# Attention scores from q and k kept once in fp32: 32-column slots, 4+4 turns, 32 small matmuls

## The chip, the cores and the metric

One core of one Trainium2 chip runs the whole kernel in one launch. The metric is the device time of one execution in microseconds (us). Lower is better.

## The reference

Two transformer blocks in a row over 32 sequences of 64 tokens with 288 channels. Each block is: layer norm with a per-sequence shift and scale, attention with 16 heads of 18 channels, a gated residual, a second modulated layer norm, an MLP 288 to 1152 to 288 with GELU, and a second gated residual. The shifts, scales and gates come from a small product of the condition vector. In the second block q and k are also normalised per head. The part that matters here:

```python
# layer 0
qkv = y @ qkv_w + qkv_b
scores = jnp.einsum('bhqd,bhkd->bhqk', q, k) / math.sqrt(hd)      # hd = 18, H = 16
attn = jax.nn.softmax(scores, axis=-1)
# layer 1
q = _ln(q, g_q)
k = _ln(k, g_k)
attn = jax.nn.softmax(jnp.einsum('bhqd,bhkd->bhqk', q, k) * HD ** (-0.5), axis=-1)
o = jnp.einsum('bhqk,bhkd->bhqd', attn, v)
```

## The kernel before

The 2048 rows of x stay in SBUF as 16 tiles of 128 rows, each holding two sequences (64 tokens each). The tiles are walked once for layer 0 (tile numbers t = 0 to 15) and once for layer 1 (t = 16 to 31). One step s handles the tiles 2s and 2s+1 in two slots, "a" and "b". `slot_1a` and `slot_1b` are the layer 0 forms and `slot_2a` and `slot_2b` the layer 1 forms; the last step of layer 0 (s = 7) takes `slot_1a` and then `slot_2b`. In a slot the attention of tile t, the q, k and v products of tile t+2, the turning and scores of tile t+1, and a part of the MLP of the pair before are interleaved. Each engine has its own program of the slot, in an order written out by hand, and the engines meet only through semaphores.

Products of accuracy near fp32 are made from fp32r parts. A value is split into a high part (rounded to fp32r by a copy) and a low part (the remainder), and the matmul multiplies high by high, high by low and low by high. For q and k this is done inside the contraction: each head has a slot of 64 columns (`SLOT`) in `qks`. For q the slot holds high, low, high, and for k high, high, low (54 columns of 18 + 18 + 18, the other ten zero). So one matmul over 64 rows gives the three products at once. The steps from the product to the softmax:

- `split_qk` on ScalarE (ACT): four casts of 128x288 write the high parts. `split_qk` on VectorE (DVE): two subtractions write the low parts. In layer 1 the source is the normalised q and k in `qks2`, in layer 0 the PSUM bank of the product.
- `turn_q`, `turn_ka`, `turn_kb` on TensorE (PE): 8 + 4 + 4 transposes of 128x128, each of one pair of heads. `turn_kb` writes over the bank in which the turned q lay, and waits for both copies of it. In layer 0 it stands between the two halves of `pv`.
- `lay_q` on ACT and on DVE: each copies 64 partitions x 1024 elements of turned q into `qT`, so that a pair of heads is a block-diagonal stationary operand. `lay_ka` and `lay_kb` on ACT copy the turned k, 128x512 each, into `kT`.
- `scores(t, i)` on PE, i = 0, 1: eight matmuls each, 128 rows by 128 columns stationary and 64 columns moving. Each gives one pair of heads of one sequence. The two halves signal `scores0` and `scores1`, and in most slots other work of PE stands between them.
- `row_max`, `shift` on DVE and `exp` on ACT, for each half; then `turn_p` on PE, `turned_p` on ACT and `low_p` on DVE give the turned probabilities, and `pv` on PE multiplies them with v. `pv` has matmuls of 64 rows, one for each of the two sequences, in the upper and the lower half of the array's rows.

`normalise` on DVE scales and places the result, `turn_o` and `project` on PE follow. `hidden(s, c)` and `second(s, j, c)` on PE are the chunks of the MLP. `spread_one`, `spread_two` and the gates bring modulation rows to the banks F and B. `head_norm`, `head_var`, `head_norm_end` on DVE and `head_scale` on GpSimd (POOL) are layer 1's norm of the heads. DVE's order at the end of `slot_2a` before, `lay_q` being the copy that the change replaces:

```python
            moments_two(s, back, 0)
            lay_q(t + 1)
            ...
            norm_two(s, back, 0)
            row_max(t + 1, 0)
            shift(t + 1, 0)
            row_max(t + 1, 1)
            shift(t + 1, 1)
```

`modulation(l, m)` at the start is the only place of the kernel that multiplies plain fp32 operands. It makes twelve products of the condition vector, each with 288 moving columns and 96 stationary ones.

## Time and profile before

| what | value |
|---|---|
| time, median of 3 runs | 851.61 us |
| the three runs | 851.61, 851.77, 839.0 us |
| span of the profiled execution | 845.6 us |
| the profiled execution's own time | not given beside its span |
| PE busy | 744.0 us (88%) |
| DVE busy | 621.3 us (73%) |
| ACT busy | 430.0 us (51%) |
| POOL busy | 343.7 us (41%) |
| mean granted TensorE clock | 0.889 of full |

The span runs from the first to the last instruction of the execution. A busy share is an average over stages that differ. Matmuls are pipelined and their ends are modelled, so the time that a run of matmuls takes is read from start to start, not from their durations. A granted clock of 1.00 is 2.4 GHz and one of 0.50 is 1.2 GHz.

### The profile page before, as it was taken

Reading aid. Unit: us, or ns where it says so; the run is one execution under the profiler, and the core shown is the slowest. Engines: PE = TensorE matmul, PEld = TensorE weight load, DVE = VectorE, ACT = ScalarE, POOL = GpSimd, SP = SyncE. Lnnn points to the kernel's source line nnn. Section 1 sums busy time; section 2 is a strip of 40 time slices with the busy share of each in tenths; the row PEclk is TensorE's granted clock in tenths of the full one; section 3 lists DMA queues with packets and bytes.
Section 4 is the critical chain, followed back from the end, with each engine's and each line's share of the span. In section 5 each row is a group of like instructions: output and inputs, shape, how many; then the busy total and the mean of one; then the engine's idle time right before and its main releaser. Section 6 shows DMA issues by size and latency. Waiting matters only on the chain.

```text
span 845.6 us, 19948 instructions
## 1 busy us (share of the span) xinstructions
PE 744.0 (88%) x7227; PEld 661.8 (78%) x7227; DVE 621.3 (73%) x1406; ACT 430.0 (51%) x842; POOL 343.7 (41%) x492
## 2 busy tenths in 40 slices
PE   3965699999999999998678888989899898989787
PEld 2555557999999999988677877979888787879777
DVE  3456545788888888887588787888888788887741
ACT  1243415666667575765265464464645454553622
POOL 4000101524334342515457265473737466483504
PEclk9985559999999999999698795998979797998979
DMA  7140303100000000000020000000000000000000
GB/s 203 66 159 1 96 1 104 39 2 2 0 0 0 0 0 0 0 1 2 2 79 2 1 1 2 16 2 1 14 0 14 0 14 0 14 0 0 16 1 29
DMA packets 11188, 18.62 MB, mean 22 GB/s; under 512 B 2010, under 2 KB 9150, under 8 KB 11140
## 3 DMA queue, kind: packets, MB, share of 16 engines
q1 hardware_dynamic: 11140, 17.98, 6.9%
q8 instruction: 30, 0.49, 0.2%
q14 instruction: 18, 0.15, 0.1%
HBM read 15.59 MB, written 2.36 MB: 21 GB/s over the span
## 4 chain that ended last, share of the span: by engine, by line
PE 67%; DVE 17%; issue 6%; ACT 5%; DMA 2%; POOL 2%; DVEq 1%; SPq 0%; POOLq 0%; ACTq 0%
PE bankM L971 15%; PE bankF L797 11%; PE bankM L956 7%; PE bankB L893 6%; PE bankF L881 5%; PE bankM L813 3%; PE bankB L797 3%; PE bankB L803 3%; PE bankB L919 3%; PE bankB L900 3%; DVE qT L1390 2%; PE bankF L822 2%; PE bankM L966 2%; PE bankF L803 1%; DVE os L1447 1%
## 5 line engine op out<-in xcount | busy, mean ns | idle before, releaser
L956 PE MATMUL bankM<-y2T,W 128*128 128x256 f32 x1008 | 152.6, 293 | 4.4 <-ACT gl L603 4.1
L956 PEld LDWEIGHTS bankM<-y2T,W 128*128 128x128 f32 x1008 | 130.3, 191 | 7.1 <-ACT gl L603 5.5
L370 POOL TENSOR_SCALAR ve<-mv 128x1 f32<-128x1 f32 x64 | 17.9, 280 | 262.4 <-DVE mv L1289 261.2
L395 POOL TENSOR_TENSOR hl<-gl,hh 128x256 fp32r<-128x256 f32 x144 | 109.0, 757 | 12.0
L797 PE MATMUL bankF<-Wqkv,yT 128*128 128x288 f32 x672 | 105.4, 312 | 7.5 <-DVE yT L1325 7.5
L971 PE MATMUL bankM<-W2h,hh 128*128 128x288 f32 x288 | 108.5, 377 | 0.0
L797 PEld LDWEIGHTS bankF<-Wqkv,yT 128*128 128x128 f32 x672 | 98.9, 203 | 8.6 <-issue 8.6
L881 PE MATMUL bankF<-ident,qks 128*128 128x128 f32 x512 | 76.8, 286 | 23.5 <-DVE qks L1379 10.3
L971 PE MATMUL bankM<-W2l,hh 128*128 128x288 f32 x288 | 93.7, 325 | 0.0
L971 PE MATMUL bankM<-W2h,hl 128*128 128x288 f32 x288 | 93.2, 324 | 0.0
L379 POOL TENSOR_TENSOR rq<-s,half 128x32 f32<-128x32 f32 x16 | 89.3, 5582 | 1.3
L393 POOL TENSOR_SCALAR hh<-gl 128x256 fp32r<-128x256 f32 x144 | 63.0, 437 | 52.8 <-issue 40.9
L881 PEld LDWEIGHTS bankF<-ident,qks 128*128 128x128 f32 x512 | 59.9, 146 | 29.8 <-issue 14.7
L893 PEld LDWEIGHTS bankB<-kT,qT 128*128 128x128 f32 x512 | 70.2, 213 | 8.2 <-issue 7.9
L893 PE MATMUL bankB<-kT,qT 128*128 128x64 f32 x512 | 71.7, 291 | 4.2 <-ACT kT L469 3.1
L385 POOL TENSOR_SCALAR v<-vr 128x288 bf16<-128x288 f32 x32 | 14.8, 461 | 140.3 <-DVE vr L1369 120.1
L971 PEld LDWEIGHTS bankM<-W2h,hh 128*128 128x128 f32 x288 | 62.3, 216 | 6.5 <-issue 4.3
L603 ACT ACTIVATE gl<-bankM 128x256 f32<-128x256 f32 x144 | 53.3, 381 | 27.6 <-PE bankM L956 21.9
L971 PEld LDWEIGHTS bankM<-W2l,hh 128*128 128x128 f32 x288 | 62.9, 218 | 0.0
L971 PEld LDWEIGHTS bankM<-W2h,hl 128*128 128x128 f32 x288 | 62.5, 217 | 0.0
L469 ACT ACTIVATE yT<-bankF 128x384 fp32r<-128x384 f32 x32 | 15.7, 491 | 80.6 <-PE bankF L803 80.5
L900 PE MATMUL bankB<-ident,prob 128*128 128x128 f32 x256 | 42.8, 296 | 14.7 <-ACT prob L562 14.5
(133 smaller groups left out, 1600.9 us busy)
## 6 DMA issues: line engine op xcount, KB each, us to landing
rawC<-in_L_cond_w_dram SPq DMA_DIRECT2D x2, 1296.0 KB
X<-in_x_dram SPq DMA_DIRECT2D x4, 576.0 KB, 7.7
rawA<-in_L_cond_w_dram SPq DMA_DIRECT2D x4, 576.0 KB
out_dram<-X SPq DMA_DIRECT2D x16, 144.0 KB, 1.8
X<-in_L_cond_ada_w_dram SPq DMA_DIRECT2D x2, 648.0 KB
rawA<-in_L_cond_w_mod_dram SPq DMA_DIRECT2D x2, 648.0 KB
rawA<-in_L_cond_qkv_w_dram SPq DMA_DIRECT2D x2, 432.0 KB
rawA<-in_L_cond_w_dram SPq DMA_DIRECT2D x6, 144.0 KB
```

The lines of the kernel that those rows point to most:

```text
L379: pool.tensor_tensor(rq[p][:, :], s2[p][:, :], half[:, 0:2 * H], ALU.pow).then_inc(S["qk_rstd"], 1)
L393: pool.tensor_scalar(hh[:, c, :], gl[:, c % 3, :], 1.0, 0.0, ALU.mult, ALU.add).then_inc(h_hi[c], 1)
L395: pool.tensor_tensor(hl[:, c, :], gl[:, c % 3, :], hh[:, c, :].bitcast(F32), ALU.subtract)\
L603: act.activation(gl[:, c % 3, :], bM[:, c % 2, 0:2 * P], ACT.Gelu_apprx_tanh).then_inc(gelu[c], 1)
L797: i = pe.matmul(o, stationary[:, a, :], moving[:, b, cols], start=(n == 0), stop=(n == len(PASSES) - 1), skip_group_check=True)
L803: i = pe.transpose(dst[:, k * P:(k + 1) * P], src[:, k * P:(k + 1) * P], ident[:, :])
L813: pe.matmul(b, cT[:, k, :], ada_row(l, k)[:, c:c + D], start=(k == 0), stop=False)
L881: i = pe.transpose(dst[:, n * P:(n + 1) * P], src[:, a * P:(a + 1) * P], ident[:, :])
L893: last_ = pe.matmul(bB[:, i, c:c + N], qT[:, pair, b, :, :].rearrange("p h q -> p (h q)"), kT[:, pair * P + b * N:pair * P + (b + 1) * N], ...
L900: last_ = pe.transpose(bB[:, i, a * P:(a + 1) * P], halves(prob[:, :])[:, i, a * P:(a + 1) * P], ident[:, :])
L956: i = pe.matmul(bM[:, c % 2, 0:2 * P], W1[:, a, c * P:(c + 1) * P], y2T[:, b, :], start=(n == 0), stop=(n == len(PASSES) - 1))
L971: i = pe.matmul(o, hid[:, c, tile], w[:, c, :], start=False, stop=(c == MC - 1 and w is W2h and hid is hl))
```

## The change

q and k are kept once, as plain fp32, in slots of 32 columns for each head (18 used, the rest zero). Four heads fill the 128 partitions after a transpose, and 16 heads need `CH` = 4 of them.

- ACT's `split_qk` becomes `slot_qk` in layer 0: one copy of 128x576 from the product's banks. In layer 1 it is gone, because `head_norm_end` writes its results for q and k directly into `qks`; before the one for k it waits until the tile before has been turned. DVE's `split_qk` is gone.
- `turn_q`, `turn_ka`, `turn_kb` become `turn_qk` at the place of `turn_q`: four transposes for q into bank F0 and four for k into bank F1. `turn_y` waits for the readers of v instead of for `ka_lay`.
- `lay_q` on ACT copies turned q (128x512) and `lay_k` on DVE copies turned k (128x512), at the places of the two `lay_q`. `lay_ka` and `lay_kb` are gone.
- `scores(t, 0)` and `scores(t, 1)` become one `scores(t)` at the place of the first: 32 matmuls with fp32 operands of 32 rows, 64 stationary and 64 moving columns. Matmul r = 0 to 3 of a group of four takes the rows 32r to 32r+31, and writes the partitions 0 to 63 or 64 to 127 (r even or odd) of bank B0 (r below 2) or B1. The semaphores `scores0` and `scores1` are raised by two of the last four matmuls.
- The order of heads in the halves changes, so `pv` and `normalise` index v and the output in another order. Their instructions stay as many and as large.

```diff
-SLOT = 64
+SLOT = 32
+CH = H * SLOT // P
...
-    qks = sb("qks", [P, 2, H, SLOT], F32R)
-    qT = sb("qT", [P, HP, 2, 2, N], F32R)
-    kT = sb("kT", [P, HP * P], F32R)
+    qks = sb("qks", [P, 2, H, SLOT])
+    qT = sb("qT", [P, CH, P])
+    kT = sb("kT", [P, CH, P])
...
-            cast(qks[:, 0, :, 0:HD], q)
-            cast(qks[:, 0, :, 2 * HD:3 * HD], q)
-            cast(qks[:, 1, :, 0:HD], k)
-            cast(qks[:, 1, :, HD:2 * HD], k, S["qk_h"])
+            act.wait_ge(S["qk_mm"], at(t + 1))
+            cast(qks[:, :, :, 0:HD], bF[:, 0:2, 0:D].rearrange("p a (h d) -> p a h d", h=H), S["qk_set"])
...
-            cast(qT[0:64, :, :, 0, :], flat(bF)[0:64, :].rearrange("p (a b q) -> p a b q", a=HP, b=2), S["q_lay"])
-        def lay_ka(t):
...
-        def lay_kb(t):
...
+            cast(qT[:, :, :], bF[:, 0, :].rearrange("p (c n) -> p c n", c=CH), S["q_lay"])
...
-        def turn_y(t, laid):
+        def turn_y(t):
             pe.wait_ge(S["spread"], at(t + 1))
-            previous(pe, S["ka_lay"], t - 1 + laid)
+            for taken in ("v_r", "v_h"):
+                previous(pe, S[taken], t)
...
-        def turn_q(t, l, entry):
+        def turn_qk(t, l, entry):
             if entry is not None:
                 pe.wait_ge(S["qk_cent"], at(t + 2 - TILES))
             if l:
                 pe.wait_ge(S["mod2_out"], at(t))
-            pe.wait_ge(S["qk_h"], at(t + 1))
-            pe.wait_ge(S["qk_l"], at(t + 1))
-            turn_pairs(0, range(HP), flat(bF), S["q_turned"])
+                pe.wait_ge(S["qk_g"], at(t + 1 - TILES))
+            else:
+                pe.wait_ge(S["qk_set"], at(t + 1))
+            for which, done in enumerate(("q_turned", "k_turned")):
+                src = qks[:, which, :, :].rearrange("p h c -> p (h c)")
+                for c in range(CH):
+                    i = pe.transpose(bF[:, which, c * P:(c + 1) * P], src[:, c * P:(c + 1) * P], ident[:, :])
+                i.then_inc(S[done], 1)
...
-            for a in range(HP // 2):
-                pair = i * HP // 2 + a
+            for c in range(CH):
                 for b in range(2):
-                    c = (2 * a + b) * N
-                    last_ = pe.matmul(bB[:, i, c:c + N], qT[:, pair, b, :, :].rearrange("p h q -> p (h q)"),
-                                      kT[:, pair * P + b * N:pair * P + (b + 1) * N], start=True, stop=True)
-            last_.then_inc(S[f"scores{i}"], 1)
+                    tokens, cols = slice(b * N, (b + 1) * N), slice((2 * c + b) * N, (2 * c + b + 1) * N)
+                    for r in range(4):
+                        rows, out_rows = slice(r * SLOT, (r + 1) * SLOT), slice(r % 2 * N, (r % 2 + 1) * N)
+                        i = pe.matmul(bB[out_rows, r // 2, cols], qT[rows, c, tokens], kT[rows, c, tokens],
+                                      start=True, stop=True, skip_group_check=True)
+                        if c == CH - 1 and b == 1 and r % 2:
+                            i.then_inc(S[f"scores{r // 2}"], 1)
...
             pv(t, 0, 0, mlp)
-            turn_kb(t + 1)
             pv(t, 0, 1, mlp)
-            turn_ka(t + 1, None)
...
+            dve.wait_ge(S["k_turned"], at(t))
+            dve.tensor_tensor(qks[:, 1, :, 0:HD], qks2[p][:, 1, :, :], heads(rq[p])[:, 1, :, :], ALU.mult)
...
-        def lay_q(t):
-            dve.wait_ge(S["q_turned"], at(t + 1))
+        def lay_k(t):
+            dve.wait_ge(S["k_turned"], at(t + 1))
             previous(dve, S["scores1"], t)
-            dve.tensor_copy(qT[64:128, :, :, 1, :], flat(bF)[64:128, :].rearrange("p (a b q) -> p a b q", a=HP, b=2))\
-                .then_inc(S["q_lay2"], 1)
+            dve.tensor_copy(kT[:, :, :], bF[:, 1, :].rearrange("p (c n) -> p c n", c=CH)).then_inc(S["k_lay"], 1)
```

## Rows read from the trace of the kernel before

**Rows 1.** The page's busy time of each engine, share of the span and instructions.

```profile
PE 744.0 (88%) x7227; PEld 661.8 (78%) x7227; DVE 621.3 (73%) x1406; ACT 430.0 (51%) x842; POOL 343.7 (41%) x492
```

**Rows 2.** Stages: length, busy time (instructions) of each engine, granted clock, DMA.

```profile
129.80:382.40 252.60, 245.15 (x2778) 228.43 (x2776) 204.56 (x473) 164.63 (x322) 88.25 (x168) 1.00 0.04 12
...
614.50:662.30 47.80, 44.07 (x446) 39.62 (x445) 39.81 (x93) 24.85 (x51) 26.81 (x33) 0.89 0.02 6
662.30:672.60 10.30, 10.30 (x115) 8.35 (x114) 7.64 (x21) 4.00 (x10) 3.51 (x5) 0.50 0.00 0
```

**Rows 3.** Groups by line and shape: busy us, mean ns, idle time before them.

```profile
L881 PE MATMUL bankF<-ident,qks 128*128 128x128 f32 x512 | 76.8, 286 | 23.5 <-DVE qks L1379 10.3 <-DVE qT L1390 9.4 <-DVE vr L1369 3.1
...
L1407 DVE TENSOR_TENSOR prob<-bankB,mx 128x512 f32<-128x512 f32 x64 | 44.2, 692 | 5.2 <-DVE mx L1401 1.7
...
L1390 DVE CAST qT<-bankF 64x1024 fp32r<-64x1024 f32 x32 | 39.3, 1228 | 1.6 <-PE bankF L881 0.6
...
L813 PE MATMUL bankM<-X,gl 96*96 96x288 f32 x24 | 12.1, 652 | 5.5 <-DMA rawC<-in_L_cond_ada_w_dram 5.5
```

**Rows 4.** PE in order of time, layer 0, a slot_1a: start, us, what.

```profile
262.27 0.63 PE L881 MATMUL bankF<-ident,qks 128*128 128x128 f32 x4 [0.47 <-DVE qT L1390]
262.99 0.24 PE L919 MATMUL bankB<-v,pTh 64*128 64x37 bf16 x6
...
263.59 0.66 PE L881 MATMUL bankF<-ident,qks 128*128 128x128 f32 x4
264.00 1.07 PE L956 MATMUL bankM<-y2T,W 128*128 128x256 f32 x7
```

**Rows 5.** DVE in order of time, the same slot_1a.

```profile
262.15 0.69 DVE L1411 TENSOR_TENSOR pTl<-bankB,pTh 128x512 f16<-128x512 f32 x1
```

**Rows 6.** PE in order of time, layer 0, the slot_1b after it.

```profile
282.48 0.21 PE L919 MATMUL bankB<-v,pTl 64*128 64x37 bf16 x4
283.28 0.24 PE L919 MATMUL bankB<-v,pTh 64*128 64x37 bf16 x6
```

**Rows 7.** PE in order of time, the plain fp32 products at the start.

```profile
42.18 1.13 PE L813 MATMUL bankM<-X,gl 96*96 96x288 f32 x4
43.15 0.65 PE L813 MATMUL bankM<-rawC,gl 96*96 96x288 f32 x2
```

**Rows 8.** Stages of pv alone (L919): length, PE, PEld, granted clock, DMA.

```profile
261.13:261.64 0.51, 0.51 (x40) 0.51 (x40) 1.00 0.00 0
570.41:571.05 0.64, 0.63 (x40) 0.64 (x41) 0.50 0.00 0
```

**Rows 9.** The chain that ended last, in a slot_2a.

```profile
654.39 1.23 DVE qT L1390
```

**Rows 10.** PE in order of time, the same slot_2a.

```profile
653.63 1.08 PE L956 MATMUL bankM<-y2T,W 128*128 128x256 f32 x7
654.55 0.60 PE L881 MATMUL bankF<-ident,qks 128*128 128x128 f32 x4
...
657.30 1.95 PE L893 MATMUL bankB<-kT,qT 128*128 128x64 f32 x16
659.08 0.55 PE L803 MATMUL bankB<-ident,ys 128*128 128x128 f32 x3
660.72 0.65 PE L900 MATMUL bankB<-ident,prob 128*128 128x128 f32 x4 [1.10 <-ACT prob L562]
```

**Rows 11.** DVE in order of time: the first row_max of the same slot_2a.

```profile
658.38 0.69 DVE L1401 TENSOR_REDUCE mx<-bankB 128x8 f32<-128x512 f32 x1 [0.41 <-PE bankB L893]
```

**Rows 12.** DVE in order of time: the first row_max of a slot_2b.

```profile
634.46 0.69 DVE L1401 TENSOR_REDUCE mx<-bankB 128x8 f32<-128x512 f32 x1
```

**Rows 13.** PE in order of time, the same slot_2b.

```profile
631.00 1.21 PE L881 MATMUL bankF<-ident,qks 128*128 128x128 f32 x8
...
632.71 0.29 PE L971 MATMUL bankM<-W2h,hl 128*128 128x288 f32 x1
633.09 1.05 PE L893 MATMUL bankB<-kT,qT 128*128 128x64 f32 x8
```

159 lines of the change are left out of this document (41 added, 118 removed).

## The prediction

> **What bounds the kernel now.** I read the page's first part, then the busy time by stages, then PE in order of time with DVE beside it. PE is busy for 88% of the span [rows 1], but that is a mean over two regimes. In layer 0, from 129.8 to 382.4 us, PE is busy for 245.15 of 252.60 us at full clock [rows 2]: there the time is PE's work, and what is taken from PE is gained. In layer 1 a pair of tiles takes about 48 us; PE is busy for 44.07 of 47.80 us, DVE for 39.81, and the granted clock is 0.89, because one stretch of 10.3 us in each pair runs at 0.50 [rows 2], which is 1.2 GHz. That stretch begins just after PE has stood still for 1.10 us at the first turn of the probabilities [rows 10]. The chain of waits shows why it stood: behind the copy of q on DVE [rows 9] come the last turns, the scores, row_max, shift and exp. So in slot_2a a gain has to be a gain of that chain, and PE's saved work alone buys nothing there.
>
> **Turns and casts.** Sixteen transposes a tile become eight. Four of the removed ones, in layer 0, stand from 263.59 to 264.00, so 0.41 us for four [rows 4], and the eight from 631.00 on in a slot_2b [rows 13] are at least twice that. The turns also sat idle for 23.5 us in total before their start [rows 3]. ACT's four casts and DVE's two subtractions go. They lie under PE's work in steady state, so I cost their removal at nothing; what hides them is the product and MLP work on PE, and without that cover they would give a further 0.8 us a tile on DVE (two of 288 elements, at 0.69 us for 512, [rows 3]). The new single cast of layer 0 and the strided results of `head_norm_end` replace operations of the same count or more: nothing.
>
> **The copy of turned k on DVE.** Before, DVE copies 64 x 1024 elements in 1.23 us [rows 3]. Now it copies 128 x 512. No such fp32 copy is in the trace; the nearest row with 512 elements read from PSUM is the subtraction of 0.69 us [rows 3]. As bounds I take 0.60 and 1.23 (no gain), and 0.69 as value: 0.54 us less in front of everything behind it on DVE. Queued behind it are `low_p` of the second half in layer 0, and `head_var`, `norm_two` and `row_max` in slot_2a.
>
> **Layer 0, slot_1a.** `pv`'s second half starts at 262.99 [rows 4], just behind `low_p` on DVE, which ran 262.15 to 262.84 right behind the 1.23 us copy [rows 3, 5]. With a copy of 0.69 us it starts 0.54 us earlier; the four transposes that stood between the halves, with 0.47 us of waiting ahead of them [rows 4], vanish into this. The four after `pv` give 0.41. Together 0.95 us.
>
> **Layer 0, slot_1b.** From the last matmuls of the first half, at 282.48, to the second half, at 283.28, pass 0.80 us [rows 6], of which I keep 0.03, because DVE would be ready: 0.77. The four transposes after it give another 0.40. Together 1.17 us.
>
> **The scores, the disputed price.** Before, sixteen matmuls take 1.78 us, 657.30 to 659.08 [rows 10], or 111 ns each. Now there are 32 with plain fp32 operands. The only such products are at the start: twelve calls on `X` leave 24 records [rows 3], so each call runs as two passes with a weight load each, and a record with 288 moving columns takes 0.97/4 = 0.243 us at full clock [rows 7], two cycles for each column. For 64 moving columns that is 54 ns, and a weight load of 64 columns of four bytes should be as long (128 columns limit the old matmuls to 111 ns). So a call is two records of 54 ns, 64 records in all: 3.46 us if nothing overlaps. How much overlaps? `pv` uses two row groups of 64 rows, alternating; at 1.2 GHz its 40 records take 0.64 us [rows 8], 16 ns each, where one record alone needs about 36.5 columns / 1.2 GHz = 30 ns of streaming. Two row groups do run at once. But in the new order the two passes of one call follow each other in the same row group, and matmuls start in program order, so the second pass of a call can share its time only with the first pass of the next. That leaves 54 ns a call, 32 x 54 = 1.73 us. The bounds are 64 x 12.6 ns = 0.81 us (the spacing of `pv` at full clock, 0.51/40, [rows 8]) and 3.46 us. I take 1.73, because the argument from order is the only one that both rows support. Going into and out of a split array costs something as well: the second half of `pv` starts at 262.99 and takes 0.51 us, to 263.50, and the next work starts at 263.59 [rows 4, 8], so I put each side at 0.09 us, 0.18 in all. Scores: 1.91 against 1.70 to 1.78, a loss of 0.2 us a slot in layer 0.
>
> The Trainium skill speaks against this point, in "TensorEngine Tiling (Array Packing)", section "Gotcha 1: PSUM Pressure": different row tiles cannot access the same PSUM bank simultaneously. Here rows 0-31 and 32-63 write bank B0, on different partitions. No row shows such a pair. The sum by this rule is the second rival.
>
> **Layer 1, slot_2a.** After the change: turns end at 653.63 [rows 10], two chunks of the MLP follow, at 0.92 us (653.63 to 654.55, [rows 10]) or a little less each, until about 655.4, both copies are done by 655.1 (654.39 + 0.69, [rows 9]), and the scores run from about 655.45 to 657.2. The first half signals only at the end now, because both halves end in the last four matmuls. With the 0.2 us that the half takes to reach DVE before (657.30 + 8 x 0.111 = 658.19, against 658.38), row_max starts at 657.4 where it started at 658.38 [rows 11]. DVE itself was ready at 657.97 (it waited 0.41), now at 657.43. Gain 0.9 us, and the rest of the chain moves with it. PE's idle time after the scores grows from 1.10 us by some 0.6.
>
> **Layer 1, slot_2b.** The first row_max starts at 634.46 without waiting [rows 12], behind DVE's own work, and the scores at 633.09 [rows 13]. PE's last work before them started at 632.71 and takes 0.13 us at full clock (288 columns at one cycle each, 0.12), so 0.25 us were a wait for the copies. With eight turns less (0.82 us) the scores run from about 632.1 to 633.85, row_max can start at 634.05, and DVE is ready at 633.9. Gain 0.4 us, although PE saves 1 us.
>
> **The sum.** Layer 0: seven slots 1a at 0.95 - 0.2 = 0.75 (5.2 us) and six full-rate slots 1b at 0.97 (5.8 us). Layer 1: eight slots 2a at 0.9 (7.2 us), eight slots 2b at 0.4 (3.2 us). For the first three tiles, partly at half clock and behind weight work, I take 3 us, between 0 and 4.9 (three tiles, eight transposes each at up to 0.2 us). Total 24.4 us. The span was 845.6; two of the three runs took 851.6 and 851.8, 6 us more, so I add 6 (a run of 839.0 lies under this span and is another kind). 845.6 - 24.4 + 6 = 827.2 us, against the median of 851.61. With the other bounds of the copy and the first tiles the forecast's own range is 818 to 837.
>
> **Rivals.**
>
> 1. *Full overlap of the four row groups.* Scores cost 0.81 + 0.18 us, 0.9 less than forecast. Layer 0 gains it in 13 slots, 12 us; in layer 1 DVE's readiness leaves nothing of it. 815 us. For it speaks that `pv`'s pairs are truly parallel [rows 8]; against it the two passes of a call in one row group. The Trainium skill, "TensorE: Matmul & The Clock Gate", section "Part 3: Packing small matmuls — row/col tiling", has tiles of different row groups start about 4 ns apart; that would be this case.
>
> 2. *Bank sharing.* If row groups that write the same bank take turns, every second junction costs 54 ns: 16 x 54 = 0.86 us a tile. 13 slots of layer 0 give back 11 us, 16 of layer 1 give back 13 us (row_max waits for the last scores there), three early tiles 3 us. 827 + 27 = 854 us, no change.
>
> 3. *Serial scores, the slower side.* If passes of different row groups don't overlap at all, the scores cost 3.46 + 0.18, 1.73 us more than forecast: in layer 0 13 x 1.73 = 22 us, in layer 1 16 x 1.73 = 28 us, early 5 us. 882 us. The change loses as soon as the scores cost over 0.8 us more than I forecast, since then the 24 us are gone (24/32). Against it speaks [rows 8].
>
> 4. *The chain in layer 1 doesn't move or the clock falls more often.* If the copy on DVE costs 1.23 as before, 29 x 0.54 is lost less what PE gives: about 12 us, 839 us. If the longer rest after the scores in slot_2a (1.10 us grows by 0.6) lengthens the stretch at 0.50 from 10.3 us [rows 2] by a third, 8 x 1.7 = 14 us, 841 us.
>
> That the change doesn't do what it says would show as still 64-column slots or 16 turns; from the code I give it nothing.
>
> **Chances.** Forecast 0.50, full overlap 0.13, bank sharing 0.15, serial 0.08, rival 4 0.14. 2% is about what a measurement of this kernel can tell from no change: 834.6 and 868.6 are the bounds. Faster: 0.47 + 0.13 + a little of rival 4 (0.03) = 0.63; slower: 0.09; same: 0.28. The range runs from 810 (full overlap with some to spare) to 855 (bank sharing, at 854), and leaves out the serial case and the tails.
>
> **What would show it.** 256 records of turns for q and k where 512 were. Score records: 2048, if each call is two. A score phase of about 1.9 us a tile from its first start to the next work; about 1.0 means rival 1, 2.8 rival 2, 3.6 rival 3. DVE's copy at about 0.69 us. A pair of tiles 1.7 us shorter in layer 0 and 1.3 us shorter in layer 1, with one stretch at 0.50 in each pair of layer 1 and none in layer 0. In slot_2a, PE's idle time ahead of the first turn of probabilities at about 1.7 us. The prediction is wrong if the scores cost another price, or if clearing the chain of slot_2a moves the clock's low stretch.

## Result, and the profile after

The changed kernel takes 799.67 us in the median of four runs (799.0 to 802.98), the kernel before in the same session 850.95: a ratio of 0.950, with a 95% interval of 0.945 to 0.955. In two later sessions it took 800.17 us against 847.12 (0.9435, 0.9357 to 0.9513) and 801.84 against 850.25 (0.9455, 0.9415 to 0.9495). The forecast, 827.2 us with a range of 810 to 855, had the sign right and the size wrong: 51 us were gained and 24 forecast. The profiled execution took 802.98 us around a span of 801.2.

The page's busy times, as in [rows 1]: PE has 58 us less to do, ACT 78, DVE 51, and POOL only 3.

```profile
PE 685.6 (86%) x8507; PEld 596.3 (74%) x8507; DVE 570.6 (71%) x1340; ACT 351.6 (44%) x666; POOL 340.8 (43%) x492
```

The stages, as in [rows 2]: the full-clock stretch of layer 0, then one pair of layer 1, counted from one fall of the clock to the next, and the stretch at half clock that follows it.

```profile
134.40:359.70 225.30, 218.17 (x3155) 201.62 (x3154) 177.89 (x434) 131.88 (x246) 88.59 (x168) 1.00 0.02 7
581.60:625.90 44.30, 39.66 (x525) 34.97 (x525) 36.59 (x89) 19.28 (x38) 26.04 (x33) 0.92 0.02 7
625.90:632.80 6.90, 6.16 (x98) 4.51 (x97) 5.77 (x13) 3.07 (x6) 5.18 (x5) 0.51 0.00 0
```

A pair of layer 1 tiles repeats every 44.3 us where it did every 47.8, and its stretch at half clock is 6.9 us long where it was 10.3. The groups, as in [rows 3]: 256 turns with 0.9 us of idle ahead of them (512 and 23.5 before), DVE's copy at 687 ns, and 2048 records of scores as foreseen. The waits of the first MLP product for a Gelu (L913) grew from 4.1 us in total to 7.6.

```profile
L835 PE MATMUL bankF<-ident,qks 128*128 128x128 f32 x256 | 34.2, 278 | 0.9 <-ACT qks L469 0.9
...
L1318 DVE COPY kT<-bankF 128x512 f32<-128x512 f32 x32 | 22.0, 687 | 2.5 <-PE bankF L835 1.9
...
L848 PE MATMUL bankB<-kT,qT 32*64 32x64 f32 x2048 | 39.1, 227 | 2.6 <-issue 2.6
```

PE in order of time in a `slot_1a`, the like of [rows 4]. From the start of the scores to the next work pass 289.13 - 288.04 = 1.09 us; the forecast had 1.91. `pv`'s two halves now follow each other without a turn between them (the last group of the second starts at 284.49), and behind them stands a wait that the forecast did not have, 0.63 us for a Gelu.

```profile
284.49 0.22 PE L876 MATMUL bankB<-v,pTl 64*128 64x37 bf16 x4
285.33 1.11 PE L913 MATMUL bankM<-y2T,W 128*128 128x256 f32 x7 [0.63 <-ACT gl L585]
...
288.04 1.16 PE L848 MATMUL bankB<-kT,qT 32*64 32x64 f32 x64
289.13 0.62 PE L913 MATMUL bankM<-y2T,W 128*128 128x256 f32 x3
```

ACT in the same slot: the Gelu is late because a table load stands between the q copy and it.

```profile
282.99 0.59 ACT L469 ACTIVATE qT<-bankF 128x512 f32<-128x512 f32 x1
283.60 1.28 ACT L585 ACT_TABLE_LOAD   x1
284.89 0.66 ACT L585 ACTIVATE gl<-bankM 128x256 f32<-128x256 f32 x2
```

PE in a `slot_2a`, the like of [rows 10]. PE idles 1.13, 1.51 and 0.74 us (before: none, 1.10 and 0.72), and the clock falls at 625.90.

```profile
620.93 1.16 PE L848 MATMUL bankB<-kT,qT 32*64 32x64 f32 x64
623.23 0.55 PE L771 MATMUL bankB<-ident,ys 128*128 128x128 f32 x3 [1.13 <-DVE ys L1242]
625.28 0.66 PE L856 MATMUL bankB<-ident,prob 128*128 128x128 f32 x4 [1.51 <-ACT prob L544]
626.67 1.11 PE L856 MATMUL bankB<-ident,prob 128*128 128x128 f32 x4 [0.74 <-ACT prob L544]
```

DVE there, the like of [rows 11]. `row_max` at 623.09 no longer waits for the scores, but for DVE's own second norm, which had waited for POOL.

```profile
621.96 0.58 DVE L1240 SCALAR_TENSOR_TENSOR ys<-ys,rs,mod 128x288 f32<-128x288 f32 x1 [0.53 <-POOL rs L372]
622.57 0.60 DVE L1242 COPY ys<-ys 128x64 f32<-128x64 f32 x1
623.09 0.68 DVE L1328 TENSOR_REDUCE mx<-bankB 128x8 f32<-128x512 f32 x1
```

The start of the kernel has no rows ahead of the prediction. First PE before (scores of tile 0 and 1 at 51.85 and 70.35, turns of tile 1 at 63.14 and 65.61, `project` of tile 0 at 74.34), then PE after.

```profile
51.85 3.60 PE L893 MATMUL bankB<-kT,qT 128*128 128x64 f32 x16
55.27 3.40 PE L797 MATMUL bankF<-Wqkv,yT 128*128 128x288 f32 x14
...
63.14 1.06 PE L881 MATMUL bankF<-ident,qks 128*128 128x128 f32 x8 [2.52 <-DVE qks L1379]
...
65.61 1.09 PE L881 MATMUL bankF<-ident,qks 128*128 128x128 f32 x4 [0.81 <-DVE qT L1390]
...
70.35 3.63 PE L893 MATMUL bankB<-kT,qT 128*128 128x64 f32 x16
73.79 0.90 PE L803 MATMUL bankF<-ident,ys 128*128 128x128 f32 x3
74.34 1.07 PE L797 MATMUL bankB<-Wout,oT 128*128 128x288 f32 x3
```

```profile
50.80 1.99 PE L848 MATMUL bankB<-kT,qT 32*64 32x64 f32 x64
52.71 3.55 PE L765 MATMUL bankF<-Wqkv,yT 128*128 128x288 f32 x14
...
59.11 1.09 PE L835 MATMUL bankF<-ident,qks 128*128 128x128 f32 x8 [0.90 <-ACT qks L469]
...
68.20 1.04 PE L765 MATMUL bankB<-Wout,oT 128*128 128x288 f32 x6 [0.77 <-DVE oT L1264]
```

At half clock the old scores take 3.4 us a tile (55.27 - 51.85, and 73.79 - 70.35) and the new ones 1.9 (52.71 - 50.80); `project` of tile 0 follows the first scores after 22.5 us before and 17.4 after.

For the experiments I use one measure by stages: the start of the last of `project`'s seven matmuls of each tile, from the trace of each kernel's profiled execution. The column before the span is the time that the granted clock stood at half between the tiles 19 and 31. In us:

| kernel | to tile 2 | tiles 2 to 13 | 13 to 19 | 19 to 31 | of it at half clock | span |
|---|---|---|---|---|---|---|
| before | 153.6 | 214.2 | 165.4 | 283.6 | 64.9 | 845.6 |
| after | 143.8 | 203.4 | 159.3 | 265.9 | 47.8 | 801.2 |
| after, again | 146.3 | 203.6 | 157.2 | 265.8 | 51.2 | 801.7 |
| after, third | 142.3 | 203.7 | 159.5 | 264.0 | 47.8 | 798.3 |
| e1 rows outer | 156.5 | 226.1 | 169.0 | 284.9 | 75.1 | 865.3 |
| e2 turns twice | 151.6 | 213.0 | 156.1 | 279.1 | 62.7 | 828.7 |
| e11 price | 148.3 | 210.9 | 161.0 | 271.0 | 54.6 | 820.0 |
| e3 copy twice | 150.7 | 202.6 | 161.8 | 276.0 | 68.3 | 819.9 |
| e4 split, layer 0 | 144.6 | 202.5 | 160.1 | 264.0 | 47.8 | 800.0 |
| e4 split, layer 1 | 143.9 | 203.3 | 157.8 | 264.4 | 47.8 | 798.2 |
| e8 before, filled | 153.2 | 214.3 | 163.3 | 267.8 | 3.4 | 827.4 |
| e7 after, filled | 146.1 | 203.3 | 153.4 | 264.9 | 20.5 | 796.5 |
| e12 price, filled | 148.7 | 211.0 | 155.2 | 261.4 | 3.4 | 805.1 |
| e9 copy twice, filled | 149.0 | 202.4 | 156.2 | 264.7 | 6.8 | 801.1 |

The stages of one kernel agree to 0.3 us in layer 0 and to 2 us in layer 1 between executions, and to 4 us at the start. The gain of 44.4 us lies 9.8 at the start, 10.8 in layer 0, 6.1 in the change-over and 17.7 in layer 1.

Layer 1 needs a finer measure. In each slot I take the time from the start of DVE's first sum over the heads (`s` from bank F) to the start of the last turn of the probabilities: this is the chain through copy, scores and softmax. In `slot_2a` I also take the time from there to the start of `turn_o`, which holds `pv` and MLP work and, in the kernel before and the changed one, most of the stretch at half clock. Means over the five `slot_2a` and four `slot_2b` with the sums of the tiles 22 to 30, in us:

| kernel | chain of `slot_2a` | from there to `turn_o` | chain of `slot_2b` |
|---|---|---|---|
| before | 11.75 | 10.17 | 11.34 |
| after | 10.88 | 8.54 | 10.29 |
| e2 turns twice | 10.93 | 9.90 | 11.08 |
| e11 price | 10.88 | 9.15 | 10.70 |
| e3 copy twice | 10.93 | 9.83 | 10.89 |
| e8 before, filled | 11.76 | 7.51 | 11.34 |
| e7 after, filled | 10.90 | 9.16 | 10.29 |
| e12 price, filled | 10.89 | 8.21 | 10.70 |
| e9 copy twice, filled | 10.94 | 8.07 | 10.88 |
| e10 table, filled | 10.88 | 9.43 | 10.29 |
| e13 | 10.39 | 10.90 | 10.29 |
| e14 | 9.90 | 9.96 | 10.29 |

The chains hardly vary between the pairs of one kernel. The middle column does: where the stretch at half clock differs from pair to pair, it ranges over up to 2 us (7.9 to 9.9 in e7). A pair, by the same sums, took 47.95 us before and 44.60 after: of the 3.35 us, the chain of `slot_2a` gave 0.87, the way to `turn_o` 1.6 and the chain of `slot_2b` 1.05.

### The profile page after: what moved, and what is told of

Its sections match the earlier page's. It is cut to its first block, busy times and chain, and to the rows that moved or that the text cites. A ratio compares the mean times of both kernels' runs of the same rounds, so it can differ in the third digit from the quotient of the medians.

```text
span 801.2 us, 21956 instructions
## 1 busy us (share of the span) xinstructions
PE 685.6 (86%) x8507; PEld 596.3 (74%) x8507; DVE 570.6 (71%) x1340; ACT 351.6 (44%) x666; POOL 340.8 (43%) x492
## 4 chain that ended last, share of the span: by engine, by line
PE 43%; DVE 15%; issue 8%; ACT 5%; POOL 5%; DVEq 0%; POOLq 0%; ACTq 0%
PE bankM L928 11%; PE bankF L765 9%; PE bankM L913 6%; PE bankB L856 3%; PE bankB L765 2%; PE bankB L771 2%; PE bankB L876 2%; DVE prob L1334 2%; PE bankF L790 2%; DVE mx L1328 2%; DVE ys L1240 2%; PE bankB L848 1%; DVE os L1374 1%; PE bankM L923 1%; POOL rq L379 1%
## 5 line engine op out<-in xcount | busy, mean ns | idle before, releaser
L913 PE MATMUL bankM<-y2T,W 128*128 128x256 f32 x1008 | 154.3, 297 | 8.4 <-ACT gl L585 7.6
L913 PEld LDWEIGHTS bankM<-y2T,W 128*128 128x128 f32 x1008 | 132.8, 195 | 12.1 <-ACT gl L585 10.0
L765 PEld LDWEIGHTS bankF<-Wqkv,yT 128*128 128x128 f32 x672 | 97.3, 199 | 11.0 <-issue 10.8
L928 PE MATMUL bankM<-W2h,hh 128*128 128x288 f32 x288 | 103.9, 361 | 0.0
L928 PE MATMUL bankM<-W2l,hh 128*128 128x288 f32 x288 | 90.7, 315 | 0.0
L928 PE MATMUL bankM<-W2h,hl 128*128 128x288 f32 x288 | 90.2, 313 | 0.0
L928 PEld LDWEIGHTS bankM<-W2h,hh 128*128 128x128 f32 x288 | 59.3, 206 | 6.7 <-issue 3.0
L928 PEld LDWEIGHTS bankM<-W2l,hh 128*128 128x128 f32 x288 | 60.0, 208 | 0.0
L544 ACT ACTIVATE prob<-prob 128x512 f32<-128x512 f32 x64 | 40.1, 629 | 36.5 <-DVE prob L1334 36.4
L1338 DVE TENSOR_TENSOR pTl<-bankB,pTh 128x512 f16<-128x512 f32 x64 | 43.8, 686 | 13.7 <-ACT pTh L469 11.2
L876 PEld LDWEIGHTS bankB<-v,pTh 64*128 64x128 f16 x1536 | 36.2, 97 | 22.4 <-issue 19.1
L856 PEld LDWEIGHTS bankB<-ident,prob 128*128 128x128 f32 x256 | 32.2, 153 | 26.9 <-ACT prob L544 26.9
L876 PE MATMUL bankB<-v,pTh 64*128 64x36 bf16 (+1 forms) x1536 | 41.5, 182 | 12.3 <-DVE pTl L1338 12.1
```

Of the source, the lines that this page charges most:

```text
L544: act.activation(halves(prob[:, :])[:, i, :], halves(prob[:, :])[:, i, :], ACT.Exp, scale=SCALE)\
L765: i = pe.matmul(o, stationary[:, a, :], moving[:, b, cols], start=(n == 0), stop=(n == len(PASSES) - 1), skip_group_check=True)
L856: last_ = pe.transpose(bB[:, i, a * P:(a + 1) * P], halves(prob[:, :])[:, i, a * P:(a + 1) * P], ident[:, :])
L876: last_ = pe.matmul(bB[:, 2 if b else i, c:c + w], p[rows, a, :], v[rows, pair, :], start=(n == 0), stop=(n == 4), skip_group_check=True)
L913: i = pe.matmul(bM[:, c % 2, 0:2 * P], W1[:, a, c * P:(c + 1) * P], y2T[:, b, :], start=(n == 0), stop=(n == len(PASSES) - 1))
L928: i = pe.matmul(o, hid[:, c, tile], w[:, c, :], start=False, stop=(c == MC - 1 and w is W2h and hid is hl))
```

## Experiments

The first five edit one thing of the changed kernel each. The ratios are to the kernel before in the same session.

**The order of the score matmuls.** e1 puts the row group in the outermost loop, e5 the batch inside the row group.

```diff
-            for c in range(CH):
-                for b in range(2):
...
-                    for r in range(4):
+            for r in range(4):
+                for c in range(CH):
+                    for b in range(2):
```

> Edit: the 32 score matmuls of a tile are issued with the row group in the outermost loop, so that eight in a row use the same 32 rows of the array; nothing else changes. Theory A (neighbours in different row groups overlap, and that is why a tile's scores take 1.1 us and not the 1.9 of the forecast): without neighbours to share with, each of the 64 records runs alone at about 54 ns, 64 x 0.054 = 3.46 us a tile, 2.4 us more; with most of it on the path in 32 tiles the time goes to 860 to 880. Rival B (a 32-row matmul of 64 columns is simply cheap, whatever the order): 800, within 2%. Rival C (the machine can look a few instructions ahead and overlaps some of them): between, 820 to 845.

```diff
             for c in range(CH):
-                for b in range(2):
...
-                    for r in range(4):
+                for r in range(4):
+                    for b in range(2):
```

> Edit: the score matmuls go through the row groups in pairs, the two batches of one row group in a row (order c, r, b in place of c, b, r); 32 matmuls as before. With the row group outermost a tile's scores took 3.3 us on the path and the time was 870. Theory A (the engine overlaps only work that stands next to each other and sits in different row groups, and the two passes of a matmul count as neighbours of the same group): four records in a row share a group, and only the last of them can overlap the first of the next, so some 3 us, 855. Theory B (each row group has a queue of its own, and the four drain side by side whatever the near order): 1.1 us, 800. The measured spacing of the records decides between them as well: near 50 ns in A, near 15 in B.

e1: 870.21 us, ratio 1.030 (1.022 to 1.039): slower than the kernel before. e5: 801.06 us, 0.9436 (0.9389 to 0.9483). The scores of one tile on PE and the work behind them, first e1, then e5:

```profile
294.73 3.40 PE L848 MATMUL bankB<-kT,qT 32*64 32x64 f32 x64
298.06 0.55 PE L771 MATMUL bankF<-ident,ys 128*128 128x128 f32 x3
```

```profile
292.32 1.30 PE L848 MATMUL bankB<-kT,qT 32*64 32x64 f32 x64
293.55 0.62 PE L913 MATMUL bankM<-y2T,W 128*128 128x256 f32 x3
```

From start to next work: 3.33 us with sixteen records of a row group in a row (52 ns a record), 1.23 with four in a row (19 ns), 1.09 with two (17 ns). So the overlap of row groups is what makes the scores cheap, and it doesn't ask for neighbours in different groups: e5's theory A is wrong, and B's 1.1 us is right to 0.14 us. Of the 2.24 us that a tile's scores cost more in e1, nearly all is paid in layer 0 (22.7 us in eleven tiles, 2.06 each) and less in layer 1 (19.0 us in twelve). The medians differ by 70 us (870.21 against 799.67) and the spans of the profiled executions by 64, so that the sum 2.24 x 32 = 72 comes so close is in part luck.

**More work on PE: turns, and the scores at the forecast's price.**

```diff
-                for c in range(CH):
+                for c in (*range(CH), *range(CH)):
```

> Edit: each of the eight transposes of q and k is issued twice in a row into the same place, 16 a tile as in the kernel before. Theory (the turns lie on the path in all 32 tiles, at the price of the forecast, 0.41 us for four at the full clock and 0.82 for eight): 0.82 x 32 = 26 us, 826. Rival (in layer 0 they are behind other work of the PE queue, and only the chain of the first slot of layer 1 pays): 0.9 x 8 = 7, 807.

```diff
             previous(pe, S["onormed"], t)
+            for k in range(8):
+                pe.transpose(bB[:, 1, k % CH * P:(k % CH + 1) * P], ident[:, :], ident[:, :])
```

> Edit to the changed kernel: eight turns of the identity (0.82 us at the full clock) ahead of the 32 score matmuls of every tile, their output overwritten by the scores, so that a tile's scores take the 1.91 us of the forecast. Theory (the price of the scores is the one term that was wrong, all else of the sum holds): 826, within 4. Rival (the forecast's gain of the rest was wrong too): 812 or less if the scores are covered in one of the layers, 838 or more if not.

e2: 825.68 us, 0.9764 (0.9691 to 0.9837). e11: 822.18 us, 0.967 (0.961 to 0.973). Both came out at the time of their theory. 0.82 us of PE a tile cost 22 to 26 us between the medians (neither ran in a session with the unedited changed kernel, and by the ratios to the kernel before it is 14 to 28), and with the forecast's price of the scores the span is 820.0, where the forecast's sum gave 845.6 - 24.4 = 821.2. The stages say where e11's 18.8 us of span stand: 4.5 at the start, 7.5 in layer 0, 1.7, and 5.1 in layer 1.

The sum agrees, its parts don't. Against the kernel before, e11 gained 5.3 us at the start, 3.3 in the eleven tiles of layer 0, 4.4 in the change-over and 12.6 between tiles 19 and 31. The forecast has 3, 9.5, 4.1 and 7.8 for these. Layer 0 gave 6 us less, layer 1 5 and the start 2 us more, and that these cancel is luck. Nor are e2's turns paid as the same 0.8 us everywhere: 0.87 a tile in layer 0, nothing in the chain of `slot_2a`, 0.79 in that of `slot_2b`, and 1.4 a pair on the way to `turn_o`, where e2 stands longer at half clock.

**The copy on DVE.**

```diff
+            dve.tensor_copy(dump[:, :, :], bF[:, 1, :].rearrange("p (c n) -> p c n", c=CH))
             dve.tensor_copy(kT[:, :, :], bF[:, 1, :].rearrange("p (c n) -> p c n", c=CH)).then_inc(S["k_lay"], 1)
```

> Edit: VectorE copies the turned k a second time into a scratch tile ahead of the copy that the scores wait for, so that its part between turn and scores takes 1.37 us in place of 0.69, as one copy of the kernel before did (1.23). Theory (the copy is bare only in the first slot of a layer 1 pair, eight times, and partly in the second; in layer 0 the v matmuls cover it): 0.69 x 8 = 5.5, 805, at most 811 if the second slot pays as well. Rival (VectorE is the engine that sets the pace in all of layer 1 and much of layer 0, so its every instruction counts): 0.69 x 32 = 22, 822.

819.92 us, 0.968 (0.960 to 0.976). The rival's number, but not by its reason: layer 0 pays nothing (202.6 us against 203.4), layer 1 10 us and the start 7. The theory is wrong in its place too: the chain of `slot_2a` takes 10.93 us in place of 10.88, so the copy is covered there, and it is `slot_2b` that pays for it, 10.89 in place of 10.29. The two parts of a pair, and DVE's wait for turned o:

```profile
637.70:682.10 44.40, 40.52 (x521) 36.04 (x521) 35.82 (x86) 18.16 (x36) 24.05 (x33) 0.88 0.02 7
682.10:695.80 13.70, 12.49 (x122) 10.14 (x123) 9.88 (x25) 4.25 (x9) 6.74 (x5) 0.50 0.00 0
```

```profile
696.26 0.42 DVE L1264 TENSOR_TENSOR oT<-bankB,oT 128x256 fp32r<-128x256 f32 x1 [2.08 <-ACT oT L470]
```

In this pair the stretch at half clock has doubled to 13.7 us, and now DVE waits 2.08 us for o to be turned where it waited 0.60 in the changed kernel: the MLP chunks in front of `turn_o`, which stood at full clock from 632.8 us on in the changed kernel, are all inside the stretch here.

**The casts and subtractions.** Their results go to scratch tiles and are not used; the turns wait for them.

```diff
+            q, k = (bF[:, a, 0:D].rearrange("p (h d) -> p h d", h=H) for a in range(2))
+            shadow(q, k, None, None)          # ACT: two casts of 288 beside the real one of 576
...
+                shadow(t + 2, 0)              # DVE: two subtractions of 288, at split_qk's place
...
+                pe.wait_ge(S["sc_l"], at(t + 1))
```

> Edit: in layer 0 alone, ScalarE makes two further casts of 288 elements and VectorE two subtractions of 288 elements into scratch tiles at the places where the kernel before split q and k, and the turns wait for them; their results are not used. Theory (the split was bare in the first tiles, where nothing stands between the q and k product and the turns, and covered afterwards): 5 to 8 us, all of it by tile 2; 806. Rival of the forecast (the split cost nothing anywhere): 800. Rival (it cost in every tile of layer 0 because ScalarE or VectorE is late there): 1.1 to 1.6 us x 16, 818 to 825.

> Edit: the split of q and k put back in layer 1 alone: ScalarE makes four casts of 288 elements and VectorE two subtractions of 288 into scratch tiles at their old places, and the turns wait for them; the results are not used. Theory (the forecast's: covered on ScalarE, and VectorE's two subtractions are 0.8 us of the engine that sets the pace of the first slot of a pair, so partly paid): 0.4 to 0.8 us a tile, 7 to 13 us, 807 to 813. Rival (they delay the turns, the turn of the second slot above all, and the low-clock stretch grows back from 6.8 to 10.2 us a pair): 2.5 to 3 us a pair, 22 us, 822. Rival (nothing): 800.

Layer 0: 803.88 us, 0.9513 (0.9436 to 0.9589). Layer 1 (four casts, two subtractions): 802.85 us, 0.9471 (0.9426 to 0.9516). Neither can be told from the changed kernel (the 7 to 13 us of layer 1's theory don't show either), and no stage is longer than in the changed kernel's own three executions by more than 0.6 us. My theory for layer 0 (5 to 8 us at the start) fell. It looked well founded: the wait of 7.25 us for the subtraction ahead of the turns of tile 2 had gone from the trace. e4 brings it back, and shows why it was worth 1.1 us: first e4's rows, then those of the changed kernel.

```profile
89.69 1.94 PE L851 MATMUL bankF<-ident,qks 128*128 128x128 f32 x8 [7.21 <-DVE lo L1335]
...
99.21 2.23 PE L796 MATMUL bankM<-rawA,gl 96*96 96x288 f32 x4 [1.92 <-DMA rawC<-in_L_cond_w_mod_dram]
...
113.14 1.98 PE L864 MATMUL bankB<-kT,qT 32*64 32x64 f32 x64
```

```profile
82.10 1.09 PE L835 MATMUL bankF<-ident,qks 128*128 128x128 f32 x8
88.69 0.42 PE L790 MATMUL bankB<-mods,sel 96*128 96x288 bf16 x1 [5.50 <-DVE y2T L1264]
...
98.14 2.23 PE L781 MATMUL bankM<-rawA,gl 96*96 96x288 f32 x4 [3.34 <-DMA rawC<-in_L_cond_w_mod_dram]
...
112.08 1.98 PE L848 MATMUL bankB<-kT,qT 32*64 32x64 f32 x64
```

PE's turns stand 7.6 us earlier in the changed kernel, but behind them it waits 5.50 us for the same busy DVE and 3.34 us for a transfer. The next scores come 1.06 us earlier.

**The clock in layer 1.** The filler turns the identity where PE idled in `slot_2a`. Its output is not read. The numbers of turns are 10, 14 and 6 in e7 and e9, 2, 14 and 6 in e12, and 12 and 6 in e8, whose kernel had no idle ahead of `turn_y2`.

```diff
             scores(t + 1)
+            idle_turns(10)
             turn_y2(t)
+            idle_turns(14)
             turn_p(t + 1, 0)
+            idle_turns(6)
             turn_p(t + 1, 1)
```

> Edit: in the first slot of each layer 1 pair TensorE turns the identity 10 times after the scores, 14 times between turn_y2 and the first turn of the probabilities and 6 times between the two turns of these, where it idled for 1.13, 1.51 and 0.74 us in the changed kernel; the output is overwritten unread. Theory (the clock falls to half after each of these idles, for 6.8 us a pair, and half of such a stretch is lost; what the change gave beyond its instructions in layer 1 is this stretch getting shorter): with the idle filled the low-clock stretch is gone or shorter, up to 3.4 us a pair back, 780 to 792. Rival (the low clock has another cause, and the filler only adds work to the path): 800 to 812.

> Edit to the kernel before: in the first slot of each layer 1 pair TensorE turns the identity 12 times between turn_y2 and the first turn of the probabilities and 6 times between the two, where it idled 1.10 and 0.72 us; the output is not read. In the changed kernel the like of it took 55 us off the time at the half clock and only 2 off the time. Theory (in the kernel before the low-clock stretch of 10.3 us a pair reaches into work that the second slot waits for, the second layer of the MLP and turn_o, so here it was paid; what the change won in that stretch is what the filler wins here): 1 to 1.8 us a pair, 836 to 842 against 847. Rival (the low clock costs nothing in the kernel before either, and the gain of the second slot has another source): 847. Rival (full gain of the clock, half of 10.3 us a pair): 812.

> Edit: the k copy made twice, as in the run that gave 820, and the filler turns in the first slot of layer 1 besides. In that run the low-clock stretch had grown from 6.8 to 10.2 or 13.7 us a pair and VectorE waited 2.08 us for turned o in place of 0.60. Theory (the copy itself costs about 0.7 us in the first slot only, and the rest of its 20 us is the longer low-clock stretch): with the filler 805 to 809. Rival (VectorE's time is paid in both slots, the clock has no part in it): 818 to 822.

> Edit: the eight turns of the run before, and the filler turns (2, 14, 6) in the first slot of each layer 1 pair, so that TensorE does not idle there. Theory (one gain: in layer 1 the 0.8 us a tile is paid mostly through a longer low-clock stretch, and with the clock kept up the chain there hides half of it): 26 us less the 8 to 12 that layer 1 pays through the clock, 812 to 816. Rival (two gains: the price is paid in full at any clock): 824.

e7: 798.3 us, 0.941 (0.936 to 0.946); e8, the kernel before with the filler: 827.51 us, 0.975 (0.969 to 0.982); e9: 800.88 us, 0.942 (0.937 to 0.948); e12: 808.72 us, 0.952 (0.946 to 0.958). PE of e7 in that place is without idle, and the work behind it stays at full clock in this pair. The last line is the start of `pv`'s second half, 5 us later:

```profile
618.84 1.31 PE L856 MATMUL bankF<-ident 128*128 128x128 f32 x10
620.08 0.55 PE L771 MATMUL bankB<-ident,ys 128*128 128x128 f32 x3
620.46 1.69 PE L856 MATMUL bankF<-ident 128*128 128x128 f32 x14
622.13 0.66 PE L861 MATMUL bankB<-ident,prob 128*128 128x128 f32 x4
622.62 0.82 PE L856 MATMUL bankF<-ident 128*128 128x128 f32 x6
623.53 0.66 PE L861 MATMUL bankB<-ident,prob 128*128 128x128 f32 x4
...
628.50 0.24 PE L881 MATMUL bankB<-v,pTh 64*128 64x37 bf16 x6 [1.63 <-DVE pTl L1346]
```

One pair of layer 1 in e8, then in e12: the clock is 1.00 throughout.

```profile
599.90:645.30 45.40, 42.33 (x467) 38.81 (x466) 40.03 (x93) 24.85 (x50) 27.16 (x33) 1.00 0.02 6
```

```profile
620.40:664.70 44.30, 41.29 (x567) 37.55 (x564) 36.71 (x90) 19.49 (x38) 26.75 (x33) 1.00 0.02 7
```

Filler wins 20 us in the kernel before (847.5 to 827.5, in one session) and 2 in the changed one (800.2 to 798.3, within the noise). e8's theory had the place right and the size too small (836 to 842 expected); e7's gave 780 to 792 and is wrong, and e9 and e12 came out 4 and 3 us under the lower ends of theirs. (For the gain at half clock that e8's text gives as 55 us, the traces have 93.8 against 41.3 us after 390 us, so 52.)

Two things hold e7 back. Its clock still fell in some pairs: 20.5 us at half between tiles 19 and 31, where e8 and e12 have 3.4. And once the turns are on time, `pv`'s second half waits 1.63 us for the low parts of the probabilities. DVE makes these behind the scaling of q and k, which had itself waited 0.53 us for `rq`, an operation of 5.44 us on POOL. The same wait of 1.63 us stands in every full pair of e9, e10 and e12; e8 has up to 0.95 us there, and the kernel before and the changed kernel none: PE arrives later there, at half clock. So behind `slot_2a` another chain, of POOL and DVE, takes over as soon as PE is on time.

The copy and the scores' price, at a clock near 1.00: e9 takes 264.7 us between tiles 19 and 31 where e3 took 276.0, and e12 261.4 where e11 took 271.0, while in layer 0 the price costs as much as without the filler (7.7 us). They are not free in layer 1: the chain of `slot_2b` grows by 0.59 us with the second copy and by 0.41 with the price, with filler and without. The totals hide this beside e7's 264.9, because e7 stood at half clock for longer. The rest of what these edits cost in layer 1 without filler, some 6.5 of the 10.1 us of e3 and half of the 5.1 of e11, went with a longer stretch at half clock.

**Towards a faster kernel.** e6 loads the Gelu table where ACT idled; e10 adds filler (6, 12, 6); e13 is e6 with filler (0, 12, 6) and POOL's two instructions for the second norm moved ahead of `hidden(s, 6)`; e14 also puts `row_max`, `shift` and `exp` ahead of the rest of that norm and `turn_y2` behind the turned probabilities, with filler (16, 6); e15 is e6 with filler (2, 14, 6) and e11's eight turns in layer 1 alone.

```diff
+            if mlp is not None:
+                load_gelu()          # one-element Gelu on ACT, first in slot_1a
             gate_one(t)
```

> Edit to the changed kernel: a one-element Gelu activation on ScalarE at the start of the first slot of each layer 0 pair that has MLP work, so that the 1.28 us table load stands in ScalarE's idle of 1.32 us there and not between the q copy and the first Gelu. Theory (since the change, the third MLP matmul group of this slot waits 0.80 us for a Gelu that came late because of this load; that wait ate part of what the scores gave in layer 0): the wait goes, 0.6 to 0.8 us in seven pairs, 795. Rival (TensorE waits for the next thing at once, a Gelu or copy after it): 800.

> Edit to the changed kernel: the early Gelu table load and filler turns (6, 12, 6) together. Theory (the two stand in different layers, so what each gives adds up: about 4 to 5 us and 2 us): 793. Rival (neither gives anything that can be measured): 800.

> Edit to the changed kernel: early Gelu table load, filler turns (0, 12, 6), and GpSimd's two small instructions for the second norm put ahead of its seventh MLP split in the first slot of layer 1, where VectorE waited 0.53 us for them just before the maxima of the scores. Theory (that wait stands on the chain to the turned probabilities): 0.5 us in eight slots on top of the 793 of the run without it, 789. Rival (the maxima wait for the scores themselves as soon as the wait is gone): 793.

> Edit to the last one: in the first slot of layer 1 VectorE takes maxima and subtractions of the scores ahead of the second half of the second norm, ScalarE the exponentials ahead of y2's cast, and TensorE turns y2 last, with 16 and 6 filler turns. Theory (the first slot of layer 1 ends with the chain scores, maximum, subtraction, exponential, turn, and these start 1.1 us after they could): 0.8 to 1.1 us in eight slots, 781 to 784. Rival (y2, now later, holds up gate and pv of the second slot by as much): 789 to 793.

> Edit to the changed kernel: early Gelu table load in layer 0; in layer 1 alone eight turns of the identity ahead of every tile's scores and, in the first slot of a pair, 2, 14 and 6 after them. Theory (in layer 1 a chain off TensorE sets the pair, so these 0.8 us cost nothing there and keep the clock up; layer 0 gains 0.7 us a pair by the table): a pair of layer 1 44.3 us without a low-clock stretch, a pair of layer 0 36.5, and 786 to 790 against 800. Rival (the eight turns are paid in layer 1 once layer 0 no longer is late): 796 to 802.

The changed kernel itself ran beside the second batch and beside e15:

> The changed kernel once more, unedited, as the measure for the other runs of this call. Every theory: 800, within 0.5%.

> The changed kernel unedited, as the measure for the run beside it: 800, within 0.5%.

ACT in e6: the load stands ahead of the gate, and the Gelu follows the q copy at once.

```profile
277.55 1.28 ACT L554 ACT_TABLE_LOAD   x1
...
281.08 0.59 ACT L469 ACTIVATE qT<-bankF 128x512 f32<-128x512 f32 x1
281.56 0.67 ACT L589 ACTIVATE gl<-bankM 128x256 f32<-128x256 f32 x2
```

e6 gives 3.5 us in layer 0 (tiles 2 to 13 in 199.9 us, 203.4 without it), as its theory had it, but its time was 800.62 us, 0.942 (0.935 to 0.949): its profiled execution lost 1.7 us again between tiles 19 and 31 and stood at half clock for 54.6 us there, where the changed kernel has 47.8. e10 took 793.18 us, 0.933 (0.927 to 0.939), as its theory said. e13 took 804.02 us, 0.944 (0.938 to 0.950), where 789 or 793 was expected, and e14 798.75 us, 0.939 (0.934 to 0.944), neither the 781 to 784 of its theory nor its rival's 789 to 793.

Both edits did shorten the chain that they aimed at: 10.88 us in e10, 10.39 in e13, 0.49 less as its theory had it, and 9.90 in e14, another 0.49 where 0.8 to 1.1 were expected. But the way from there to `turn_o` grew. In e13 `pv`'s second half now waits 2.8 us, not 1.6, for a DVE that waits 1.7 us for POOL (DVE first, then PE):

```profile
630.30 0.65 DVE L1307 TENSOR_TENSOR shared<-shared,rq 128x288 f32<-128x288 f32 x1 [1.72 <-POOL rq L379]
...
632.96 0.28 PE L887 MATMUL bankB<-v,pTh 64*128 64x37 bf16 x6 [2.81 <-DVE pTl L1352]
```

In e14 that wait is 1.3 us in most pairs; what else lengthened the way to `turn_o` was not traced. Nor were e13's order of POOL and its smaller filler told apart. An earlier softmax alone buys little here.

e15 took 792.1 us, 0.9325 (0.928 to 0.937), against 0.9455 (0.9415 to 0.9495) for the changed kernel in the same session: 1.4% faster than it and the fastest of all, tied with e10, but short of its theory's 786 to 790. Its gain stands in layer 0 (199.8 us) and the change-over (154.0); between tiles 19 and 31 it took 264.0 us, as the changed kernel did beside it.

## Why the prediction was wrong

**The step that failed is the price of the scores**: "the second pass of a call can share its time only with the first pass of the next", and so 1.73 + 0.18 us. Measured are 1.09 us to the next work, 0.82 less. The bounds held: the forecast had 0.81 + 0.18 for full overlap, and 3.46 + 0.18 for serial records against 3.33 in e1. The value between them was taken by an argument on order that no row showed, while the row that did exist, `pv`'s 0.51/40 = 12.8 ns a record [rows 8] (the prediction has 12.6), pointed at full overlap. That argument is refuted by e5. e11 puts the forecast's price back and costs 18.8 us of the 20 us by which the span was missed (801.2 against 821.2). So this one term is most of the miss; that e11's total also meets the forecast's is luck in part, since other errors of 2 to 6 us cancel in it. Bank sharing (rival 2) is refuted as well: the four row groups write two banks, so had those of one bank taken turns, two records at most would run at a time, and 64 of 54 ns would take 1.73 us and not 1.09. The Trainium skill's rule in "TensorEngine Tiling (Array Packing)", section "Gotcha 1: PSUM Pressure", does not show here for tiles on different partitions of a bank, and the measurement decides.

**Why rival 1, with the right price, gave 815 and not 800.** It let layer 1 gain nothing from cheaper scores, because DVE would not be ready. For the chain of `slot_2a` that is so (10.88 us with either price); in `slot_2b` 0.41 us a pair were to be had. And layer 1 did not run at full clock. The forecast saw the stretch of 10.3 us at 0.50 [rows 2] and took it for given ("one stretch at 0.50 in each pair"), and where it priced the stretch (rival 4) it let it only grow. It shrank to 6.9 us. Between tiles 19 and 31 the gain was 17.7 us where six pairs at 1.3 us had been forecast, 7.8, and 1.6 us of the 3.35 a pair stand on the way to `turn_o`. With filler in both kernels 2.9 us of the 17.7 are left by e7, whose clock still fell, and 6.4 by e12, which has e8's clock and the dearer scores. That is the second term missing: work that PE does at half clock and for which others wait. Why the stretch shrinks, though PE idles longer ahead of it (1.13 + 1.51 + 0.74 us against 1.10 + 0.72), stays open; shown is only that it vanishes when the idle is filled, and grows when work is added (e2, e3, e11).

**Point by point.** 
- Turns: 0.41 us for four, and paid on the path. e2 pays 25.5 us for eight in 32 tiles, 0.80 each, which is right as a mean; in `slot_2a` they are paid only on the way to `turn_o`.
- Casts and subtractions at nothing: right, by both e4 runs to within their intervals of 0.5 to 0.8%.
- The copy on DVE at 0.69: 0.687 measured. But it is not bare in `slot_2a`: 0.69 us more lengthen that chain by 0.05 us and the one of `slot_2b` by 0.6, with filler and without. The rest of what they cost in layer 1 came through the clock: 11 us between tiles 19 and 31, e3 against e9.
- Layer 0: forecast 9.5 us over the eleven tiles, measured 10.8. The total hides two errors. By e11 the cheaper scores gave 7.5 us more than I had counted, and the rest only 3.3 (214.2 against 210.9), 6.2 less: e6 assigns 3.5 of that to the new wait for Gelu, the other 2.7 were not traced.
- `slot_2a`: 0.9 us forecast. From the head sums to the last turn of probabilities passed 662.09 - 650.34 = 11.75 us before and 626.67 - 615.80 = 10.87 after, so 0.88. That is the forecast's number, but not quite its chain: eight more turns, the dearer scores or a second copy move it by 0.05 us at most, since the maxima now stand behind the second norm and its wait of 0.53 us for POOL (without that wait, in e13, it is 0.49 us shorter). `slot_2b`: 0.4 forecast, 1.05 measured in its chain; with the forecast's price of the scores (e11) it is 0.64. The other 1.6 us of the pair are the stretch at half clock behind `slot_2a`, for which the sum has no term.
- The start: 3 us forecast, 9.8 measured in this execution and 7.3 to 11.3 in the three. In part it stands at half clock, where the scores gain 1.5 us a tile and not lose 0.2, and in tile 1 the waits for the subtraction and for the copy are shorter (2.52 and 0.81 us before, 0.90 after). How much each of these gives was not measured; with the forecast's price of the scores (e11) 5.3 us are left.
- The last step of the sum, 6 us from span to time, was 1.8 (802.98 - 801.2). For the kernel before, later executions show 2.0 (853.73 against a span of 851.7). This is 4 us of the miss.
- Serial scores (rival 3): 882 us forecast, 870 measured in e1, with the order of the loops as its whole cause.

## What to carry to other kernels

Small matmuls in different row groups of the array overlap almost fully here, a record every 17 ns for 64 columns in fp32, with up to four records of one group in a row and not with sixteen: put the group in the innermost loop, since the same 32 matmuls with it outermost cost 70 us. When parts of a forecast can cancel, compare it stage by stage and not by its total. A stretch at half clock is part of the price of everything ahead of it: before costing an edit in such a stage, ask which waits lie inside the stretch, and measure once with the idle of TensorE filled, which showed in one run that 20 us of the kernel before hung on the clock. And a wait of 7 us in the trace of an engine is worth only what is left after the next wait behind it: e4 shows this for the start, and e7 and e13 for layer 1.

## What the runs showed of the hardware

- A plain fp32 matmul of 32 rows and 64 columns leaves two records. Two, four or sixteen records of the same row group in a row cost 17, 19 and 52 ns a record, all from start to next work at full clock. Were each record to wait for the one before it in its group, and a later group's for the last of an earlier one to start, four in a row would cost at least 3 x 52 / 4 = 39 ns a record (an estimate from e1's 52 ns). At the 19 ns measured, later groups begin while records of an earlier one are still to come.
- At half clock the same 64 records take 1.91 us to the next work, 1.75 times the 1.09 at full clock.
- Turns whose result nobody reads made a kernel 20 us faster (847.5 to 827.5), by keeping the granted clock at 1.00 from 577 to 818 us, where in each pair it had stood at 0.50 for 10.3 of each 47.8 us.
